# Graph layer on one core: the sort's last row pass left out, a maximum for the chunk's last tile, chunk rows unpacked and turned in two parts

## The edit

After the last turn of phase 17 the 7 row exchanges (14 instructions) are left out, so that the 128 keys of a chunk stay in some order among themselves. The chunk's last tile is now taken from the maximum of its keys, in a new tile `top`. The store of the chunks waits for ScalarE's copy instead of VectorE's exchanges. The fetches count on two semaphores, four on the first and three on the second. Unpacking, turning and the copy of the indices run first for columns 0 to 511, then for 512 to 895; in each part the targets are turned before the sources, each as soon as it is unpacked.

```diff
...
             gray = sb("gray", [P, 1], I32)
             bits = sb("bits", [P, 8], I32)
             sign = sb("sign", [P, 8])
+            top = sb("top", [P, BLOCKS])
             tile_i = sb("tile_i", [P, BLOCKS], I32)
             tile_f = sb("tile_f", [P, BLOCKS])
             before_t = sb("before_t", [P, NT])
...
             g_mm = sem("g_mm")
             g_ready = sem("g_ready")
             gt_out = sem("gt_out")
-            sorted_ = sem("sorted")
             chunks_out = sem("chunks_out")
             tiles_counted = sem("tiles_counted")
             tiles_mm = sem("tiles_mm")
             units_ready = sem("units_ready")
             owners_out = sem("owners_out")
             owners_in = sem("owners_in")
-            items_in = sem("items_in")
+            items_in = [sem(f"items_in{n}") for n in range(2)]
             unpacked = sem("unpacked")
             item_mm = sem("item_mm")
             low_ready = sem("low_ready")
...
                 turned = (1 - at + k - ROW_PHASES) % 2
                 homes[k] = (at, 1 - at, turned, 1 - turned)
                 at = (1 - turned + ROW_PHASES) % 2
-            sorted_at = at
+            sorted_at = 1 - turned
             HALF_BANKS = ((0, 512), (512, WIDTH))
 
 
...
                     pool.memset(hmask[g * HD:g * HD + HD, g * HD:g * HD + HD], 1.0).then_inc(hm, 1)
                     pool.wait_ge(hm, g + 2)
 
-                pool.wait_ge(sorted_, 1)
+                pool.wait_ge(rows_in, 2 * (PHASES - ROW_PHASES))
                 pool.dma_start(chunk_d.rearrange("(b p) c -> p b c", p=P), by_block(key[sorted_at].bitcast(I32))).then_inc(chunks_out, 16)
                 pool.wait_ge(chunks_out, 16)
                 pool.wait_ge(units_ready, 1)
...
                 for b in range(BLOCKS):
                     pool.indirect_dma_start(
                         out=by_block(key[1 - sorted_at].bitcast(I32))[:, b], out_offset=None, in_=chunk_d,
-                        in_offset=bass.IndirectOffsetOnAxis(ap=item_chunk[:, b:b + 1], axis=0)).then_inc(items_in, 16)
+                        in_offset=bass.IndirectOffsetOnAxis(ap=item_chunk[:, b:b + 1], axis=0)).then_inc(items_in[b // 4], 16)
 
                 pool.wait_ge(gt_out, 16 * NT)
                 pool.wait_ge(idx_ready, 1)
...
                         in_cols(a, 1 << (k - ROW_PHASES - 1 - n))
                         a = 1 - a
                     v.sem_inc(cols_done, 1)
-                    v.wait_ge(rows_in, 2 * (k - ROW_PHASES))
-                    for n in range(ROW_PHASES):
-                        in_rows(b, 1 << (ROW_PHASES - 1 - n))
-                        b = 1 - b
-                    v.sem_inc(rows_done if k < PHASES else sorted_, 1)
+                    if k < PHASES:
+                        v.wait_ge(rows_in, 2 * (k - ROW_PHASES))
+                        for n in range(ROW_PHASES):
+                            in_rows(b, 1 << (ROW_PHASES - 1 - n))
+                            b = 1 - b
+                        v.sem_inc(rows_done, 1)
 
 
                 found = key[sorted_at].bitcast(I32)
                 taken = key[1 - sorted_at].bitcast(I32)
-                link(v.tensor_scalar(tile_i[:], by_block(found)[:, :, P - 1], KEY_BITS + 7, 63, ALU.logical_shift_right, ALU.bitwise_and))
+                v.wait_ge(rows_in, 2 * (PHASES - ROW_PHASES))
+                link(v.tensor_reduce(top[:], by_block(key[sorted_at]), AX, ALU.max))
+                link(v.tensor_scalar(tile_i[:], top[:].bitcast(I32), KEY_BITS + 7, 63, ALU.logical_shift_right, ALU.bitwise_and))
                 link(v.tensor_copy(tile_f[:], tile_i[:]))
                 v.wait_ge(fold_out, FOLDS)
                 v.wait_ge(scaled, 2 * KC + 1)
...
                 link(v.tensor_tensor(item_tile[:], unit_ids[:], item_tile[:], ALU.subtract))
                 link(v.tensor_copy(item_chunk[:], item_tile[:]))
                 v.sem_inc(units_ready, 1)
-                v.wait_ge(items_in, 16 * BLOCKS)
                 mask = (1 << KEY_BITS) - 1
-                ch.tick(v.tensor_scalar(found, taken, mask, None, ALU.bitwise_and))
-                link(v.tensor_scalar(src_i.bitcast(I32), taken, KEY_BITS, mask, ALU.logical_shift_right, ALU.bitwise_and))
-                ch.tick(v.tensor_copy(dst_f, found))
-                for b in range(BLOCKS):
-                    ch.tick(v.tensor_scalar(by_block(low_f)[:, b], by_block(src_i.bitcast(I32))[:, b], item_base[:, b:b + 1],
-                                            None, ALU.add))
-                ch.settle()
-                v.sem_inc(unpacked, 1)
-                v.wait_ge(item_mm, 4)
                 for n, (lo, hi) in enumerate(HALF_BANKS):
+                    v.wait_ge(items_in[n], 16 * ((hi - lo) // P))
+                    ch.tick(v.tensor_scalar(found[:, lo:hi], taken[:, lo:hi], mask, None, ALU.bitwise_and))
+                    link(v.tensor_scalar(src_i.bitcast(I32)[:, lo:hi], taken[:, lo:hi], KEY_BITS, mask,
+                                         ALU.logical_shift_right, ALU.bitwise_and))
+                    link(v.tensor_copy(dst_f[:, lo:hi], found[:, lo:hi]))
+                    v.sem_inc(unpacked, 1)
+                    for b in range(lo // P, hi // P):
+                        ch.tick(v.tensor_scalar(by_block(low_f)[:, b], by_block(src_i.bitcast(I32))[:, b], item_base[:, b:b + 1],
+                                                None, ALU.add))
+                    ch.settle()
+                    v.sem_inc(unpacked, 1)
+                    v.wait_ge(item_mm, 2 * n + 1)
                     ch.tick(v.tensor_copy(by_item(idx_s[:])[:, lo // P:hi // P], by_block(bank[2 + n][:, 0:hi - lo])))
                 ch.settle()
                 v.sem_inc(idx_ready, 1)
...
                         step += 1
 
                 for half, (lo, hi) in enumerate(HALF_BANKS):
-                    a.wait_ge(item_mm, half + 1)
+                    a.wait_ge(item_mm, 2 * half + 2)
                     a.activation(by_item(low[:])[:, lo // P:hi // P], by_block(bank[half][:, 0:hi - lo]), ACT.Copy).then_inc(low_ready, 1)
 
                 for n in range(NT):
...
                 pe.wait_ge(tiles_counted, 1)
                 pe.wait_ge(rows_in, 2 * (PHASES - ROW_PHASES))
                 pe.matmul(bank[0][:, 0:NT], ones[:], before_t[:], start=True, stop=True).then_inc(tiles_mm, 1)
-                pe.wait_ge(unpacked, 1)
-                for to, from_ in ((0, low_f), (2, dst_f)):
-                    for b in range(BLOCKS):
-                        mm = pe.transpose(bank[to + b // 4][:, b % 4 * P:b % 4 * P + P], by_block(from_)[:, b], ident[:])
-                        if b in (3, BLOCKS - 1):
-                            mm.then_inc(item_mm, 1)
+                for half, (lo, hi) in enumerate(HALF_BANKS):
+                    for n, (to, from_) in enumerate(((2, dst_f), (0, low_f))):
+                        pe.wait_ge(unpacked, 2 * half + n + 1)
+                        for b in range(lo // P, hi // P):
+                            mm = pe.transpose(bank[to + half][:, b % 4 * P:b % 4 * P + P], by_block(from_)[:, b], ident[:])
+                        mm.then_inc(item_mm, 1)
 
                 pe.wait_ge(low_ready, 2)
                 pe.wait_ge(idx_ready, 1)
```

## The computation

```python
xn = layernorm(x)
agg = segment_sum(xn[src], dst, 6250)      # sum over each node's edges; order within a node is free
gnn = ((agg + xn) @ W1 + b1) @ W2 + b2
x = x + gnn + mix(xn)                      # linear attention and a 4x wide MLP
x = x + ffn(layernorm(x))                  # 8 experts, the best 2 for each node
```

## Baseline

| what | value |
| --- | --- |
| median of three executions | 2276.45 us (2272.34 to 2279.12) |
| the profiled execution's own time | 2275.94 us |
| span of its profile | 2274.1 us |
| mean granted TensorE clock | 0.929 |
| busy: PE, DVE, POOL, ACT | 84%, 80%, 55%, 34% |
| last row pass of the sort, DVE L595 and L596 | 259.79 to 268.12 us |
| store of the chunks, POOL L472 | issued at 268.81 us, 3.9 us to landing |
| first of 7 fetches of chunk rows, POOL L477 | 273.61 us |
| gathers L488 issued from 400 to 800 us | 309, at granted clock 0.92 |
| gathers L488 issued from 800 to 1200 us | 318, at granted clock 1.00 |

### Profiler output for the unedited kernel

How to read it: one execution, slowest core, us unless ns; L and a number is a source line. 1 busy time by engine, 2 the same in 40 slices (tenths; PEclk the granted TensorE clock), 3 DMA queues, 4 the chain that set the end, 5 groups by cost and what they waited for, 6 DMA issues and landing times. The chain is left out here.

```text
span 2274.1 us, 39221 instructions
## 1 busy us (share of the span) xinstructions
PE 1916.9 (84%) x11060; PEld 1683.7 (74%) x11060; DVE 1809.6 (80%) x5049; ACT 772.0 (34%) x1591; POOL 1249.5 (55%) x1134
## 2 busy tenths in 40 slices
PE   3665378877677899999999999945999999999997
PEld 2554255555466788888888887945999999999997
DVE  9777678888878677777777776477899999999995
ACT  1443111111110111111111111241666676666764
POOL 0000167777777677777777776001555655565553
PEclk9678689999888999999999999568999999999998
DMA  6233246666666444444444443351788888888883
GB/s 201 86 105 113 63 141 190 181 190 182 206 222 194 120 133 133 132 133 134 141 137 134 132 135 93 114 168 57 218 234 239 224 226 234 238 226 228 231 239 72
DMA packets 247628, 374.14 MB, mean 165 GB/s; under 512 B 36968, under 2 KB 188141, under 8 KB 247502
## 3 DMA queue, kind: packets, MB, share of 16 engines
q1 hardware_dynamic: 178644, 222.95, 30.6%
q0 software_dynamic: 64096, 145.69, 24.5%
q10 hardware_dynamic: 4762, 4.06, 0.6%
HBM read 305.54 MB, written 67.05 MB: 164 GB/s over the span
## 5 line engine op out<-in xcount | busy, mean ns | idle before, releaser
L488 POOL DMA_INDIRECT b_arena<-gt_d,b_idx x880 | 841.9, 957 | 289.0 <-issue 256.9
L1168 PE MATMUL b_bank<-b_arena,b_hot 128*128 128x256 f32 x1760 | 466.9, 396 | 98.0 <-DVE b_hot L703 49.0
L717 DVE TENSOR_TENSOR g_acc<-g_acc,b_bank 128x256 f32 x880 | 368.5, 419 | 182.9 <-PE b_bank L1168 179.9
L1168 PEld LDWEIGHTS b_bank<-b_arena,b_hot 128*128 128x128 f32 x1760 | 336.4, 198 | 191.7 <-DVE b_hot L703 106.8
L1675 POOL DMA_INDIRECT out<-b_yw,r_slot_row x112 | 205.7, 1837 | 249.2 <-DVE b_yw L1801 232.2
L1709 PE MATMUL b_bank<-b_part 128*128 128x256 f32 x2688 | 334.3, 284 | 3.7 <-DVE b_part L1805 3.7
L1709 PEld LDWEIGHTS b_bank<-b_part 128*128 128x128 f32 x2688 | 329.0, 193 | 4.0 <-issue 4.0
L703 DVE TENSOR_SCALAR_CACHE_REDUCE b_hot<-g_iota_b,b_low 128x128 f32<-128x128 f32 x880 | 297.4, 339 | 20.2 <-issue 14.0
L1762 ACT ACTIVATE b_hT<-b_bank,w_vec 128x256 f32<-128x256 f32 x448 | 225.2, 503 | 205.4 <-PE b_bank L1709 203.9
L1723 PE MATMUL b_bank<-b_w_hi,b_part 128*128 128x256 f32 x896 | 257.9, 288 | 0.0
L1723 PE MATMUL b_bank<-b_w_lo,b_part 128*128 128x256 f32 x896 | 253.3, 283 | 0.0
(11 more groups left out here) (294 smaller groups left out, 2769.1 us busy)
## 6 DMA issues: line engine op xcount, KB each, us to landing
w_E<-in_ffn_W SPq DMA_DIRECT2D x112, 1024.0 KB, 6.9
b_arena<-gt_d,b_idx POOLq DMA_INDIRECT x880
kx_d<-b_groups SPq DMA_DIRECT2D x49, 256.0 KB, 3.5
b_groups<-kx_d SPq DMA_DIRECT2D x7, 1792.0 KB, 10.1
w_b2e<-in_ffn_b SPq DMA_DIRECT2D x56, 128.0 KB, 3.4
g_acc<-in_x SPq DMA_DIRECT2D x7, 896.0 KB, 16.2
xn_d<-b_groups SPq DMA_DIRECT2D x49, 128.0 KB, 1.8
xT_d<-b_groups SPq DMA_DIRECT2D x49, 128.0 KB, 1.8
```

The source lines that it names most:

```text
L488: pool.indirect_dma_start(out=rows[:, i % RING], out_offset=None, in_=gt_d, in_offset=bass.IndirectOffsetOnAxis(ap=idx_s[:, i:i + 1], axis ...
L717: v.tensor_tensor(tile, tile, item_bank(i), ALU.add).then_inc(added, 1)
L1168: pe.matmul(item_bank(i), hot[:, i % (2 * UNIT)], rows[:, i % RING], start=True, stop=True).then_inc(summed, 1)
```

## A guess before measuring

One dependent chain of about 35 us between sort and edge gather was taken to set the pace; 5.65 us (sort's end) plus 5.5 (unpacking tail) made 11 us less, 2265.5 us, range 2259 to 2272.

## On the chip

Run time went down by 0.53%.

| | before | after |
| --- | --- | --- |
| median | 2273.70 us (2271.81 to 2279.12, 7 runs) | 2263.39 us (2258.02 to 2266.00, 7 runs) |
| the profiled execution's own time | 2275.94 us | 2263.39 us |
| span of its profile | 2274.1 us | 2261.6 us |
| granted TensorE clock, mean | 0.929 | 0.927 |
| gathers issued in 400 us of the lower clock | 309 (400 to 800 us) at 0.92 | 310 (389 to 789 us) at 0.91 |

The ratio is 0.9947, with a 95% interval of 0.9935 to 0.9959: 0.53% less, or 12 us (9.3 to 14.8); the two medians alone lie 10.31 us apart. The forecast was 2265.5 us, 11 us less than the 2276.45 us that three runs of the kernel before had given.

What follows compares the result with a forecast made beforehand.

Steps and rivals of the forecast that it cites:

- the wait for TensorE: At the count's matmul, queued behind eight projections until 264.18 us: 1.5 us of the sort's earlier count would be lost.
- the shift reaches the end in full: At the first of 880 GpSimd gathers, 1.25 us apart: whatever it gains was expected to reach the kernel's end.
- The unpacking tail: From the last fetch's landing to the first gather: 9.17 us would shrink to about 3.7, a gain of about 5.5.
- The sort's end: Last row pass before the count, replaced by a maximum: count moves from 269.85 to about 264.2 us, 5.65 us gained.
- The maximum that replaces the exchanges: On VectorE ahead of the count, over 896 elements: at most 1.3 us, by proportion from a 343-element reduction.
- The forecast's way to the other side: In the gather stage, lower clock lasting 600 us longer: about 17 us lost, time 2282 us; slower had chance 0.06.

## Afterwards

### Why the prediction came out near, and which of its terms was mis-sized

The main cause: the stretch between the sort's last turn and the first of the 880 gathers is one chain, the change shortened it from 34.23 to 22.07 us, 12.16 us less, and GpSimd's gathers carried that to the end. Measured were 12 us (ratio 0.9947, 0.9935 to 0.9959, or 9.3 to 14.8 us); forecast were 11 (2265.5 us against a measured 2263.39). The profile's 12.16 us is one execution of each kernel, and the missing 1.1 us of the forecast lie in one of its terms, the wait for TensorE. With that wait at 1.37 us, as one execution of another kernel had it, the chain would have shown about the forecast's 11 us (an estimate: 12.16 - 1.20).

- That the shift reaches the end in full held. Over seven kernels, the first gather lay anywhere from 279.80 to 320.23 us, and from it to the end it always took 1977.7 to 1981.7 us. With 28 extra exchange passes put ahead of the count the chain grew by 32.8 us and the time by 35.5 (31 to 40). With the exchanges left out and unpacking kept in one part, the time fell by 8 us (5.5 to 10.7).
- The unpacking tail was forecast to give 5.5 us, with 3.7 us left behind the last landing. It gave 5.42 with 3.75 left. With the two parts alone, exchanges kept, the time fell by 4.8 us (2.5 to 7.1). The overlap with the last three fetches makes 3.40 us of the 5.42: that much came back when VectorE waited for all fetches before the first part. How the other 2.02 us divide between the smaller pieces and turning the targets first was not measured.
- The sort's end was forecast to give 5.65 us and gave 6.75. The maximum that replaces the exchanges took 1.09 us where at most 1.3 were allowed. The mis-sized term is the new wait: "1.5 us of it lost to the new wait", since TensorE would still be in the eight projections (matmuls that stand ahead of the count's in its queue). The mechanism was there: the wait was 1.15 and 1.37 us above that of the kernel before in two other kernels without the exchanges, and with the projections moved behind the count nothing of it was left. But in the changed kernel's profile it was 0.17 us.
- Why it was so short: counted from ScalarE's copy of the last turn, the forecast had TensorE ready for the count 5.55 us in (264.18 - 258.63), and the count's weights were loaded 4.40 us in (265.05 - 260.65). Of these 1.15 us, 0.58 are in the reading: 264.18 us is the modelled end of the last projection, while its weight load was at 263.17 us and loads came 0.43 us apart, so the count could have loaded at about 263.60. The changed kernel bears this out: its count was loaded 0.43 us behind the last projection's load and 0.59 us ahead of the projections' modelled end (261.05 + 4.59 = 265.64). The other 0.57 us are the clock, which rose earlier there: the projections took 4.59 us, against 5.16 in the kernel before and 5.57 and 5.79 in the two kernels with the longer waits. That part was luck of the execution. The term has no one size; it was 0.2 to 1.4 us in the executions seen.
- A cost that the forecast did not have: the operation that makes tile numbers took 0.62 us instead of 0.17, as it now runs while GpSimd issues the store of the chunks. It makes VectorE's own way to the count 0.45 us longer, and so the wait for TensorE shorter. It cost the changed kernel's profiled execution little or nothing, because the count's load came right behind the projections' loads, at their spacing. With the projections moved behind the count it counts: there the load came 0.12 us behind VectorE's last step.
- The forecast's way to the other side, a lower clock that lasts longer in the gather stage, did not come: 310 gathers were issued in 400 us at a granted clock of 0.91 against 309 at 0.92, and 319 against 318 at 1.00 in the next 400.

### What to carry to other kernels

Where stages pass through one short serial stretch ahead of a long, evenly paced stage, microseconds taken from the stretch can reach the end, whatever the engines' shares say; here they did, from 12 us less to 33 us more. Count the stretch from the instruction before it to the first of the stage behind. When a chain is shortened, look at what stands ahead of its next step in the other engine's queue; independent work that was free there can become a wait. Take the end of that queue from the next weight load rather than from the modelled end of a matmul, and give a range that covers both clocks.

### What the runs showed of the hardware

A small VectorE operation (`tensor_scalar`, 128 partitions by 7 numbers) took longer beneath a GpSimd DMA issue. In the changed kernel it ended at 263.56 us, and the issue of the store, 262.41 + 1.17, at 263.58; without exchanges and with one part 267.62 and 267.64; with both waits first 265.69 and 265.72; with the projections behind the count 260.85 and 260.87. It took 0.62 us each time. Where 28 more passes put it 34 us behind the store's issue it took 0.17, as in the kernel before, where it ran ahead of the store. Its operand, the new tile, was the same in all of these but the kernel before, so it isn't the cause.

The Trainium skill, "SBUF — State Buffer", section "Who interferes with whom", says that a VectorE operation of this kind can take the port pair that it shares with GpSimd, and that then "Whoever issues first gets the shared pair for the whole instruction". It fits that the store's issue began first each time and that the two ended 0.02 to 0.03 us apart; that the ports are the reason isn't shown. Nor does every issue hold such an operation up: with the two parts alone, a `tensor_scalar` of 128x512 that began at 279.68 us, beneath the issue of a fetch (279.61 to 280.56), took 0.43 us, the same as with both waits first, where no issue ran. The same section holds that on this chip a reduction never contends; the count's reduction, which ran beneath the store's issue in the kernel before, took 0.51 us, as the next one of 343 elements did without it.

The identical code ahead of the change took from 257.9 to 265.3 us in the seven profiles. TensorE's clock has a part in that: the 14 turns of one phase of the sort, at 96.6 us in both profiles, took 1.83 us at a granted clock of 1.00 in the kernel before and 3.35 us at 0.50 in the changed one. The spread is more than half of the gain, and is why intervals and not start times were compared.
